# Vision tower with a mixture of experts: another order for the first four units of each expert phase, and a shorter DVE sequence per unit

## The edit

For units 0 to 3 of both phases PE, DVE and ACT run their stages in an order given by hand (`head`), and the general steps leave those calls out. On DVE the position of the second expert is found by four passes with a summing output, one for each block, instead of three passes over all four blocks; the registers that hold the b2 offsets are loaded before the destination is computed; gate plus one is computed on ACT. ACT's general step in phase A does residual before staging. After the first transpose of each phase PE runs no extra matmuls.

```diff
-        def units(eng, *stages, looped=LAPS):
+        def units(eng, *stages, looped=LAPS, head=()):
+            for f, u in head:
+                f(0, u)
             def step(n, r):
                 for lag, f in stages:
+                    if isinstance(n, int) and n == 0 and (f, r - lag) in head:
+                        continue
                     if r >= lag:
                         f(n, r - lag)
...
                     m.then_inc(turned, 1)
-                    keep_busy(1)
+                    if older(n, r, 1):
+                        keep_busy(1)
...
+            def first_units(turn, hidden, outs):
+                order = [(turn, 0), (hidden, 0)]
+                for u in range(1, HEAD):
+                    order += [(turn, u), (outs, u - 1), (hidden, u)]
+                return order
...
-                v.tensor_tensor(found[0], kc[:, K_IOTA:K_IOTA + E].unsqueeze(1).to_broadcast([P, UB, E]),
-                                xin[r][:, :, E1:E1 + 1].to_broadcast([P, UB, E]), ALU.is_equal).then_inc(a_route, 1)
-                v.wait_ge(a_route, 3 * u + 1)
-                v.tensor_tensor(found[1], found[0], first1.unsqueeze(1).to_broadcast([P, UB, E]), ALU.mult
-                                ).then_inc(a_route, 1)
-                v.wait_ge(a_route, 3 * u + 2)
-                v.tensor_reduce(gate[r][:, 3, :], found[1], AX.X, ALU.add).then_inc(a_route, 1)
-                v.wait_ge(a_route, 3 * u + 3)
+                for k in range(UB):
+                    m = v.scalar_tensor_tensor(found[0][:, k, :], kc[:, K_IOTA:K_IOTA + E], xin[r][:, k, E1:E1 + 1],
+                                               first1, ALU.is_equal, ALU.mult, accum_out=gate[r][:, 3, k:k + 1])
+                m.then_inc(a_route, 1)
+            def dest_unit_a(n, r):
+                u = unit(n, r)
+                v.wait_ge(a_route, u + 1)
                 v.tensor_tensor(ydst[r][:], gate[r][:, 3, :], xin[r][:, :, RANK1], ALU.add).then_inc(a_dst, 1)
             def gates_unit(n, r):
                 u = unit(n, r)
-                v.wait_ge(a_exp, u + 1)
-                v.tensor_scalar(gate[r][:, 1, :], gate[r][:, 0, :], 1.0, None, ALU.add).then_inc(a_gate, 1)
-                v.wait_ge(a_gate, 3 * u + 1)
+                v.wait_ge(a_exp, 2 * u + 2)
                 v.reciprocal(gate[r][:, 2, :], gate[r][:, 1, :]).then_inc(a_gate, 1)
...
+            first_a = []                                            # DVE
+            for u in range(HEAD):
+                first_a += [(route_unit, u), (owners_a, u), (dest_unit_a, u)]
+                if u >= 1:
+                    first_a += [(y_unit_a, u - 1)]
+                first_a += [(gates_unit, u), (b2_unit_a, u)]
+            units(v, (0, stage_a), (0, route_unit), (1, owners_a), (0, dest_unit_a), (0, gates_unit), (1, b2_unit_a),
+                  (2, y_unit_a), looped=WHOLE_LAPS, head=first_a)
...
                 act.activation(gate[r][:, 0, :], xin[r][:, :, GAP], ACT.Exp).then_inc(a_exp, 1)
+                act.wait_ge(a_exp, 2 * unit(n, r) + 1)
+                act.activation(gate[r][:, 1, :], gate[r][:, 0, :], ACT.Identity, bias=onef[:]).then_inc(a_exp, 1)
...
+            for u in range(HEAD):                                   # ACT
+                first_a += [(stage_a, u), (copy_a, u), (residual_unit, u), (relu_a, u)]
+            units(act, (0, residual_unit), (0, stage_a), (0, copy_a), (1, relu_a), looped=WHOLE_LAPS, head=first_a)
+            for u in range(HEAD):
+                first_b += [(stage_b, u), (copy_b, u), (relu_b, u)]
+            units(act, (0, stage_b), (0, copy_b), (1, relu_b), head=first_b)
```

More of the change, by code:

```diff
@@ L78 @@
 UNITS = NHALF // UH
+HEAD = 4
 STAGED_V = 2
@@ L253, in tower @@
         hid = [reuse(W) for _ in range(2)]
-        found = [reuse(UB * E).rearrange("p (k c) -> p k c", k=UB) for _ in range(2)]
+        found = [reuse(UB * E).rearrange("p (k c) -> p k c", k=UB)]
         gate = [reuse(4 * UB).rearrange("p (a k) -> p a k", a=4) for _ in range(RING)]
@@ L860, in _ @@
             hidden_b, outs_b = products_unit(False, b_xT, b_wv, b_ws, b_hid, b_hmm, b_y, b_ymm)
-            units(pe, (0, turn_unit(a_in, arrived_a, a_turn, a_xT)), (1, hidden_a), (2, outs_a), looped=WHOLE_LAPS)
+            def first_units(turn, hidden, outs):
[3 more added lines that the diff above has]
+                return order
+            turn_a = turn_unit(a_in, arrived_a, a_turn, a_xT)
+            turn_b = turn_unit(b_in, arrived_b, b_turn, b_xT)
+            units(pe, (0, turn_a), (1, hidden_a), (2, outs_a), looped=WHOLE_LAPS, head=first_units(turn_a, hidden_a, outs_a))
             keep_busy(8)
@@ L867, in _ @@
             keep_busy(1)
-            units(pe, (0, turn_unit(b_in, arrived_b, b_turn, b_xT)), (1, hidden_b), (2, outs_b))
+            units(pe, (0, turn_b), (1, hidden_b), (2, outs_b), head=first_units(turn_b, hidden_b, outs_b))
         @block.vector
@@ L1370, in gates_unit @@
                 u = unit(n, r)
-                v.wait_ge(a_exp, u + 1)
-                v.tensor_scalar(gate[r][:, 1, :], gate[r][:, 0, :], 1.0, None, ALU.add).then_inc(a_gate, 1)
-                v.wait_ge(a_gate, 3 * u + 1)
+                v.wait_ge(a_exp, 2 * u + 2)
                 v.reciprocal(gate[r][:, 2, :], gate[r][:, 1, :]).then_inc(a_gate, 1)
-                v.wait_ge(a_gate, 3 * u + 2)
+                v.wait_ge(a_gate, 2 * u + 1)
                 v.tensor_tensor(xin[r][:, :, GAP], gate[r][:, 0, :], gate[r][:, 2, :], ALU.mult).then_inc(a_gate, 1)
@@ L1394, in stage, with owners_of, owners_a, add_b2 @@
                 m.then_inc(staged, 1)
-            def add_b2(n, r, by_whole, table, weight, done):
+            added = [v.alloc_register(f"added{k}") for k in range(UH)]
+            def owners_of(n, r, by_whole, table):
                 entries = tbl_row[0:1, table, bass.ds(unit(n, r) * UH, UH)]
+                if by_whole and whole(n):
+                    v.load(added[0:UB], entries.rearrange("o (k h) -> o k h", h=2)[:, :, 0])
+                else:
+                    v.load(added, entries)
+            def owners_a(n, r):
+                owners_of(n, r, True, 2)
+            def add_b2(n, r, by_whole, weight, done):
                 span = P if by_whole and whole(n) else HALF
[L1399 to L1402, removed]
                 for k in range(W // span):
-                    e = v.snap(owners[k], min_val=0, max_val=(E - 1) * C)
+                    e = v.snap(added[k], min_val=0, max_val=(E - 1) * C)
                     first, block_ = k * span % P, k * span // P
@@ L1420, in b2_unit_a @@
                 u = unit(n, r)
-                v.wait_ge(a_gate, 3 * u + 3)
+                v.wait_ge(a_gate, 2 * u + 2)
                 v.wait_ge(a_h, u + 1)
-                add_b2(n, r, True, 2, lambda k: gate[r][:, 2, k:k + 1], a_b2)
+                add_b2(n, r, True, lambda k: gate[r][:, 2, k:k + 1], a_b2)
             def y_unit_a(n, r):
@@ L1429, in y_unit_a @@
                 add_y(n, r, lambda k: gate[r][:, 2, k:k + 1], a_ymm, a_y)
-            units(v, (0, stage_a), (0, route_unit), (0, gates_unit), (1, b2_unit_a), (2, y_unit_a), looped=WHOLE_LAPS)
+            first_a = []
[6 more added lines that the diff above has]
+                  (2, y_unit_a), looped=WHOLE_LAPS, head=first_a)
             v.wait_ge(tbl1_in_row, 16)
@@ L1438, in b2_unit_b @@
             def b2_unit_b(n, r):
-                add_b2(n, r, False, 4, lambda k: xin[r][:, k, GAP:GAP + 1], b_b2)
+                owners_of(n, r, False, 4)
+                add_b2(n, r, False, lambda k: xin[r][:, k, GAP:GAP + 1], b_b2)
             def y_unit_b(n, r):
@@ L1445, in y_unit_b @@
                 add_y(n, r, lambda k: xin[r][:, k, GAP:GAP + 1], b_ymm, b_y)
-            units(v, (0, stage_b), (0, dest_unit), (0, b2_unit_b), (2, y_unit_b))
+            first_b = []
+            for u in range(HEAD):
+                first_b += [(stage_b, u), (dest_unit, u)]
+                if u >= 1:
+                    first_b += [(y_unit_b, u - 1)]
+                first_b += [(b2_unit_b, u)]
+            units(v, (0, stage_b), (0, dest_unit), (0, b2_unit_b), (2, y_unit_b), head=first_b)
         @block.scalar
@@ L1620, in _ @@
             act.wait_ge(tbl_in_row, 16)
-            units(act, (0, stages(0, True, a_ymm, a_ws)), (0, residual_unit), (0, copies(a_turn, a_hmm, a_xT)),
-                  (1, relus(a_hmm, a_ymm, a_hid)), looped=WHOLE_LAPS)
-            act.wait_ge(tbl1_in_row, 16)
-            units(act, (0, stages(3, False, b_ymm, b_ws)), (0, copies(b_turn, b_hmm, b_xT)), (1, relus(b_hmm, b_ymm, b_hid)))
+            stage_a, copy_a, relu_a = stages(0, True, a_ymm, a_ws), copies(a_turn, a_hmm, a_xT), relus(a_hmm, a_ymm, a_hid)
+            first_a = []
+            for u in range(HEAD):
+                first_a += [(stage_a, u), (copy_a, u), (residual_unit, u), (relu_a, u)]
+            units(act, (0, residual_unit), (0, stage_a), (0, copy_a), (1, relu_a), looped=WHOLE_LAPS, head=first_a)
```

(6 more changed lines are left out.)

## The computation

```python
logits = xf @ Wr + br
topk_logits, topk_idx = jax.lax.top_k(logits, TOP_K)          # TOP_K = 2, E = 64
gates = jax.nn.softmax(topk_logits, axis=1)
combine = jnp.zeros((T, E)).at[jnp.arange(T)[:, None], topk_idx].add(gates)
for e in range(E):
    h = jax.nn.relu(xf @ W1[e] + b1[e])                       # 64 -> 128
    y = h @ W2[e] + b2[e]                                     # 128 -> 64
    out = out + combine[:, e:e + 1] * y
h = h + out                                                   # 16388 rows of 64, float32
```

## Where the time went without the edit

| what | us |
|---|---|
| median of 3 runs | 815.68 (813.39 to 816.09) |
| the profiled execution: time, span | 815.06, 812.8 |
| phase A: first load issued, first send of GpSimd | 348.38, 366.13 |
| phase A: last send starts | 583.10 |
| phase B: first transpose on PE, first send | 588.24, 601.69 |
| phase B: last send of the chain starts | 805.68 |

### One profiled run, no edit

The page is one execution under the profiler, slowest core; times in us unless marked ns, Lnnn a source line. Parts: engine busy times, 40 slices in busy tenths (PEclk is TensorE's granted clock), DMA queues, the critical chain, the costliest instruction groups (busy, mean ns, idle before and its releaser), DMA issues.

```text
span 812.8 us, 18295 instructions
## 1 busy us (share of the span) xinstructions
PE 677.9 (83%) x5036; PEld 457.7 (56%) x5036; DVE 579.8 (71%) x2286; ACT 445.8 (55%) x1534; POOL 465.9 (57%) x457
## 2 busy tenths in 40 slices
PE   1699999999998962879988778897899999999930
PEld 1256655666565652347655556565377777777720
DVE  5337899988998778747667788888177878787720
ACT  3657756565666442068877576664055556555500
POOL 0000445654568455707777777666537777777775
PEclk9799999999999786789999999888799999999975
DMA  8221599960000260323333233220132222222200
GB/s 289 71 54 28 164 169 166 168 101 17 18 20 22 85 258 17 83 41 87 86 80 79 74 72 77 70 54 20 39 86 74 79 79 77 76 75 77 79 18 0
DMA packets 85341, 65.64 MB, mean 81 GB/s; under 512 B 34888, under 2 KB 76643, under 8 KB 84947
## 3 DMA queue, kind: packets, MB, share of 16 engines
q1 hardware_dynamic: 69826, 45.77, 26.5%
q0 software_dynamic: 14464, 18.94, 8.2%
q10 hardware_dynamic: 978, 0.08, 0.1%
HBM read 30.33 MB, written 33.24 MB: 78 GB/s over the span
## 4 chain that ended last, share of the span: by engine, by line
PE 36%; DVE 30%; issue 9%; POOL 6%; ACT 5%; DVEq 4%; SPq 4%; DMA 4%; POOLq 0%; ACTq 0%
PE ps_turn L804 9%; POOL out L602 4%; PE ps_k L839 4%; PE ps_q L839 4%; PE ps_conv L668 4%; DVE img L1408 3%; ACT norms L1507 3%; DVE img L1415 3%; DVE topi L1211 3%; SPq L519 3%; DVEq L1400 2%; DVE hot L1225 2%; DVE posf L1091 2%; PE ps_q L722 2%; DVE top L1199 2%
## 5 line engine op out<-in xcount | busy, mean ns | idle before, releaser
L580 POOL DMA_INDIRECT slot_rows<-rows,posi x128 | 144.1, 1126 | 153.8 <-DVE rows L1099 117.6
L804 PE MATMUL ps_turn<-kc 128*128 128x512 f32 x378 | 206.0, 640 | 8.1 <-DVE rows L1099 3.5
L593 POOL DMA_INDIRECT second_rows<-img,ydst x160 | 158.8, 993 | 79.6 <-issue 45.1
L602 POOL DMA_INDIRECT out<-img,ydst x160 | 156.5, 978 | 66.1 <-issue 46.0
L1408 DVE SCALAR_TENSOR_TENSOR img<-b2s,img 64x64 f32<-64x64 f32 (+1 forms) x544 | 148.0, 283 | 62.4 <-issue 33.9
L1615 ACT COPY work<-wall 128x192 f32 x216 | 58.5, 347 | 60.4 <-issue 38.8
L1507 ACT ACTIVATE norms<-norms 128x64 f32<-128x64 f32 x256 | 61.4, 243 | 37.3 <-DVE norms L1134 37.2
L804 PEld LDWEIGHTS ps_turn<-kc 128*128 128x128 f32 x378 | 63.2, 203 | 25.2 <-issue 22.5
L1577 ACT ACTIVATE img<-img 128x64 f32<-128x64 f32 x160 | 56.8, 426 | 0.0
L668 PE MATMUL ps_conv<-img,wtap 128*64 128x512 f32 x192 | 47.3, 645 | 4.0 <-DMA img<-img 4.0
L1507 ACT ACTIVATION_READ_ACCUMULATOR norms<-norms 128x1 f32 x256 | 48.1, 188 | 0.0
(11 more groups left out here) (259 smaller groups left out, 1402.9 us busy)
## 6 DMA issues: line engine op xcount, KB each, us to landing
second_rows<-empty SPq DMA_DIRECT2D x1, 10800.0 KB, 85.6
img<-second_rows SPq DMA_DIRECT2D x40, 270.0 KB
wall<-experts SPq DMA_DIRECT2D x1, 6144.0 KB, 19.7
img<-slot_rows SPq DMA_DIRECT2D x96, 35.5 KB
second_rows<-img,ydst POOLq DMA_INDIRECT x160, 2.4
out<-img,ydst POOLq DMA_INDIRECT x160
img<-slot_rows SPq DMA_DIRECT2D x128, 17.8 KB
work<-x SPq DMA_DIRECT2D x4, 512.0 KB, 6.4
```

Of the source, the lines that this page charges most:

```text
L580: nc.gpsimd.indirect_dma_start(slots, bass.IndirectOffsetOnAxis(posi[home(g)][:, t:t + 1], 0), rows[home(g)][:, t, :], None).then_inc(s_se ...
L593: nc.gpsimd.indirect_dma_start(slots1, bass.IndirectOffsetOnAxis(ydst[r][:, k:k + 1], 0), xin[r][:, k, :], None, bounds_check=last_slot, o ...
L602: nc.gpsimd.indirect_dma_start(out_rows, bass.IndirectOffsetOnAxis(ydst[r][:, k:k + 1], 0), xin[r][:, k, ACC:ROW1], None, bounds_check=las ...
L804: pe.matmul(ps_turn[:, :], ident, kc[:, 0:W], start=True, stop=True)
```

## On the chip

New time over old: 0.9895, so faster.

The changed kernel takes 805.52 us (804.73 to 810.62, 4 runs) against 815.25 us before (813.39 to 816.09): a ratio of 0.9895, 95% interval 0.9858 to 0.9933. The profiled execution of the changed kernel, at 810.62 us, was the slowest of its runs; its span is 808.4 us against 812.8.

What follows compares the result with a forecast made beforehand. DVE was taken to bound phase A's late units, with SyncE next at 6.04 us per unit, and GpSimd phase B; minus 10 us plus 2 gave about 807.5 us, range 799 to 815.

Steps and rivals of the forecast that it cites:

- The main cause: Late units of phase A: DVE falls to about 5.1 us, SyncE sets the pace; minus 10 us.
- the head of phase A would be neutral: Start of phase A: unit 0 leaves some 4 us sooner, but unit 3 falls back into the old order; neutral.
- The step that missed in size: Phase B's head: unit 3 starts GpSimd's schedule at 604.6 instead of 601.7; plus 3 us or nought, 2 in the sum.
- The mechanism: Phase B's head: ACT's serial work makes 5.9 us per unit, over GpSimd's 5.1; unit 3's last product near 618, not 613.
- something that might help: PE's clock in phase B: plus 3 us if it does not help, nought if it does.

Runs made afterwards that it cites:

- the kernel where the clock did not fall: Changed kernel with unit 3's last product on PE and its addition on DVE also in phase B's head: 802.9 us, ratio 0.9864.
- the six variants: Changed kernel with one edit each: head in A only 803.7, no heads 805.8, old DVE sequence 822.2, unit 3 in B's head 802.9, matmuls back 804.1, only register load moved 806.9.

## Review

### Why the prediction was right in sum, and where a step missed

The forecast was 807.5 us, 799 to 815; it became 805.5 (before: 815.25).

The main cause is the one forecast. In the last 16 units of phase A, whose half blocks double the loads and the b2 additions, DVE set the pace at 6.40 us per unit, 0.74 us of it idle while its sequencer loaded registers, and only 0.36 us behind it stood SyncE's queue with 6.04 us per unit. The shorter sequence brought DVE's own time in a unit to 4.91 us (forecast about 5.1), the chain of waits went over to SyncE's loads (45.8% of the stretch from 500 to 575 us), and phase A's last send ended at 574.06 us instead of 584.07, where the forecast had 574. With the old DVE sequence put back under the new order the kernel took 822.2 us, 1.1% slower than before the change; with the short sequence and no hand-given order of the first units ("head") at all 805.8 us, 1.1% faster. With only the register load moved under the lookup it took 806.9 us: as DVE needed only to pass SyncE, the other savings on DVE bought 2.2 us in phase A of the 13.4.

That the head of phase A would be neutral was near: against no heads, the phase is shorter by 1.6 to 2.9 us in the three kernels that have this head and the short sequence and no extra matmuls, though its first send comes 4 us sooner. With the old DVE sequence the same head did not shorten the phase at all (236.8 us against 234.7). An explanation that was not tested: where DVE is the limit to the end, sending the first unit sooner takes no work from it.

The step that missed in size is phase B, put into the sum at plus 2 us (3 at the most), measured at plus 5.6 (228.2 us from phase A's last send to phase B's, 222.6 before). The mechanism was there. Under the head each product with W1 ("hidden") waits for ACT, which made a unit 5.9 us long in the forecast and 5.65 us in the trace (products of units 1, 2 and 3 at 589.22, 594.88 and 600.53 us), against GpSimd's 5.1. Then comes the fall back to an order in which the next last product (with W2, "outs") waits for the transposes of two more units and a hidden product, and GpSimd is idle for 6.5 us ahead of unit 3. Moving unit 3's last product and addition into the head moved the gap to unit 4, where it was 4.4 us, 4.1 more than the usual 0.3.

What the sum lacked is the start of the phase at half clock: it took its prices from the kernel before at the full clock, and the clock stood in it only as something that might help. The first send was forecast near 13 us after phase A's last and came after 18.0: PE was at half of its clock (0.50) from 576 to 589 us, and unit 0's hidden product took 3.68 us, not 1.9. At the handover to the general order PE fell to half clock again (0.50 from 604 to 606 us) and a transpose took 1.06 us instead of 0.60; an estimate from the starts of the rows puts the loss at some 1.6 us. The gap was 2.1 us longer than in the kernel where the clock did not fall. Without the head in phase B, also with half clock at its start, the first send came after 22.4 us and the last after 226.3: against that kernel the head costs 1.9 us, and the other 3.7 of the 5.6 are there without it.

The Trainium skill, "TensorE: Matmul & The Clock Gate", section "What's actually happening", says that "the default state is throttled, and activity releases the throttle". The rows agree in this: PE idles 3.7 us ahead of phase B in the changed kernel (2.8 before) and runs at 0.50 after it; during its work the clock comes back to 1.00. That return came about 3 us after the first transpose before the change and 8 to 13 us after it in the changed kernel and its variants. The same section says that the ramp varies from run to run; no run here shows that, as each kernel has one profile. Were the matmuls left out after the first transpose to blame? With the head they were not: with them back the first product took 3.52 us and phase B 228.8. In the general order no run makes that comparison. The kernel before and the one with no heads have the same order on PE in phase B and differ there in these matmuls, in the pause ahead of it (2.83 against 3.78 us) and in the stay at half clock. So what sets the longer stay stays open.

Minus 11.3 us in phase A (223.4 against 234.7 from its first load) and plus 5.6 in phase B make minus 5.7, which would have been near 809.6 us; the medians differ by 9.7. No profile shows where the other 4 us lie. The changed kernel's profiled execution, at 810.62 us, was its slowest, 5.1 us over the median, and its first load of phase A came even later than before (349.67 us against 348.38). That load came between 344.07 and 348.53 us in the six variants, in code that the change does not touch, so part of them may lie there. Whether that is scatter or comes with the change stays open. So the nearness of 807.5 to 805.5 is in part luck: the forecast was 1.3 us short of phase A's gain and 3.6 us short of phase B's loss, and 4 us that it did not speak of made up for it. The summing passes and gate plus one each by itself were not tried alone; ACT's general order in phase A was not either, but it stood in the kernel with the old DVE sequence, which gained nothing.

### What to carry to other kernels

When an engine is the limit, look for the next one's pace before pricing a saving: past that pace little is bought (here 2.2 us of 13.4), and the cheapest edit that reaches it (here a register load moved under running passes) is nearly the whole gain. Idle time put down to "issue" just ahead of a group on the limiting engine can be its sequencer's register loads (here 0.74 us in each unit of 6.40), and the chain of waits names their line. A pace read from one unit can be that of an engine catching up: here DVE's 4.91 us was, while the loads of a unit came every 6.15 us. A shorter way to the first result is worth only what the last result gains: follow it through the handover to the general order, unit by unit, against the pace of the engine that drains, and price the start of a phase at both clocks (here 1.90 and 3.68 us for the same product).

### What was not expected of the hardware

After a pause of 3.7 to 5.9 us PE stayed at half of its clock for 10 to 17 us while it was busy for most of that time (kernel with the head in phase A only: 0.50 from 570 to 586 us), where the kernel before, after a pause of 2.8 us, was back after 6.8 us. And the clock came down again without a long pause: in the hand-given order of phase B, where PE idles some 0.8 us ahead of each hidden product, it fell to 0.50 around unit 3's in four kernels of five. The fifth has the same idle times up to there, so they alone do not settle it.
